# Rewriting the second attention of a four-layer kernel: full banks of transposed scores, two column tiles for the values, batch work inside the heads

## The chip, the cores and the metric

The kernel runs on one core of one Trainium2 chip. The metric is the device time of one execution in microseconds (us); lower is better. Three runs of the kernel before gave 2264.17, 2268.67 and 2269.51 us.

## What is computed

The reference is a chain of four residual layers, each followed by a layer norm, on an input of 4 sequences of 1024 rows of 256 numbers: an attention with one head, a mixture of experts, a second attention with eight query heads that share one key and one value head, and a gated feed-forward net.

```python
x = _layernorm(x + _L0_attn_ref(x, ...))
x = _layernorm(x + _L0_ffn_ref(x, ...))     # 8 experts, 2 per row
x = _layernorm(x + _L1_attn_ref(x, L1_attn_Wk, L1_attn_Wv, L1_attn_Wq, L1_attn_Wp, L1_attn_bp))
x = _layernorm(x + _L1_ffn_ref(x, ...))

def _L1_attn_ref(x, Wk, Wv, Wq, Wp, bp):
    ...
    k = x @ Wk
    v = x @ Wv
    q = jnp.einsum('btc,qcd->bqtd', x, Wq)
    wei = jnp.einsum('bqtd,bsd->bqts', q, k) * scale
    wei = jnp.where(causal, wei, -jnp.inf)
    wei = jax.nn.softmax(wei, axis=-1)
    out = jnp.einsum('bqts,bsd->btqd', wei, v)
    return out.reshape(b, t, -1) @ Wp + bp
```

Only this second attention, `heads_phase`, is changed. A head's dimension is 32, the rows of a sequence make 8 tiles of 128, and there are 4 batches (sequences) of 8 heads, 32 heads in all.

## The kernel before

The program runs four phases one after another: the first attention with the router, the experts (`moe_phase`), `heads_phase`, and `ffn_phase`. Inside `heads_phase` the work of each engine is written out in its own block, in a fixed order, and the engines wait for each other on semaphores; no scheduler reorders anything. The first and the last batch are written out, the two in the middle run in a loop (`each_sequence`).

A head takes two passes over its causal scores.

- **Rows (for the maximum).** `scores` (L1553, L1554) multiplies a tile of queries with the keys up to the diagonal, 128 to 1024 columns wide, and adds the mask by a bf16 matmul, into one of two PSUM tiles `S` of two banks each. VectorE takes the negative maximum of each row (`row_max`, L1853). When all eight are there, `transpose_max` (L1560) turns the 128x8 maxima, `max_rows` (L1861, L1863) splits them into two 8x128 pieces, a rounded one and its remainder, and two small DMAs (L1484, issued by GpSimd) put them into rows 96 and 97 of the head's `q_rows`, beside the three 32-row pieces of the queries that `stack` (L1472) has brought there. Three `q_rows` buffers take turns.
- **Transposed scores.** `scores_T` (L1573, mask L1576) multiplies a tile of keys with the queries of a half (512 columns). The rows of the maxima meet rows of ones in `k_rows`, so the maximum is already subtracted. There are 12 pieces a head, (half, key tile), 128 to 512 columns wide, through two one-bank PSUM tiles `ST`; ScalarE takes the exponential (L1718) of each piece into one of three `prob` buffers, and `weigh` (L1591) multiplies it with the values as f32 into `O[half]`. `v1` is 128 columns wide: 32 of values and 96 of ones, so that the sums of the softmax stand beside the result.

`copy_out` (L1681, L1682) brings each half's result and sums to SBUF, four ScalarE copies a head, and `normalise` (L1870, L1871) takes reciprocals of the sums, 32 times repeated over the partitions, and multiplies, once for each group of four heads. The row scores of the next head stand between the pieces of this one (`SCORES_AT`). At the end of a batch stand the next batch's transposes, query and key projections (`transpose_rows` L1601, `three` L1516 to L1518, `project_q`), the values' transposes (L1631), and the output projection of the last batch (`project_out`, L1611). The layer norms' last step (L1756) is on VectorE. `check` and `compare` (L1698, L1828) test one 32nd of the feed-forward weights in each head and belong to the next phase's choice of precision.

Of the kernel before, what the change touches and what calls it, by code (L numbers as in the profile page):

```python
# [6 lines left out]
F32 = mybir.dt.float32  # L7
# [6 lines left out]
P = 128  # L14
# [1271 lines left out]
def heads_phase(nc, x1_in, results, route, wkv3, wq, wp, bp_row, ident_dram, mask_dram, maskT_dram, x3_out,  # L1286
                batches, ffn_weights, flag):
# [8 lines left out]
    HALVES = SEQ // BANK  # L1296
    PER = BANK // P
    HD = wkv3.shape[2] // 4
    HEADS = D // HD
    QB = 3  # L1300
    HEADS_IN = [len(range(n, HEADS, QB)) for n in range(QB)]
    CHECK = ffn_weights.shape[1] // (batches * HEADS)
    SCALE = float(D) ** -0.5
    with ExitStack() as ctx:
# [10 lines left out]
        def sem(n):  # L1315
# [14 lines left out]
        x2 = sb("x2", [P, NT, D])  # L1330
        res = sb("res", [P, NT, D])
        x2T_hi, x2T_lo = (sb(n, [P, KD, SEQ], F32R) for n in ("x2T_hi", "x2T_lo"))
        kvT = sb("kvT", [P, SEQ])
        k_rows = sb("k_rows", [P, SEQ], F32R)
# [3 lines left out]
        nmax = sb("nmax", [P, NT])  # L1338
        nmT_hi, nmT_lo = (sb(n, [NT, P], F32R) for n in ("nmT_hi", "nmT_lo"))
        sums = sb("sums", [P, KD, SEQ])  # L1340
        att = sb("att", [P, KD, SEQ])
        z = sb("z", [P, NT, D])
        st, stA = (sb(n, [P, NT, 6]) for n in ("st", "stA"))
        mv, mvA = (sb(n, [P, NT, 2]) for n in ("mv", "mvA"))
        rstd, var, tmp = (sb(n, [P, NT]) for n in ("rstd", "var", "tmp"))
# [4 lines left out]
        miss = sb("miss", [P, HEADS])  # L1350
        misses = sb("misses", [P, 1])
# [4 lines left out]
        unread = sb("unread", [1, 1])  # L1356
        out_row = sb("out_row", [P, NT, D])
        S = [psum(f"S{n}", [P, SEQ]) for n in range(2)]
        ST = [psum(f"ST{n}", [P, BANK]) for n in range(2)]
        O = [psum(f"O{n}", [P, BANK]) for n in range(HALVES)]  # L1360

        names = ("const_in setup padded x1_in rows_ready x2_done res_done t_ps t_hi t_lo kv_ps kv_sb k_hi k_lo v_ps "
                 "v_done q_ps q_hi q_lo s_ps mx nm_ps nm_hi nm_lo st_ps ex pv_ps o_used att_done pr_ps z_done chain x3_done "
                 "x3_st st_done stA_done "
                 "check_hi compared miss_done total_ps flag_done").split()
        (const_in, setup, padded, x1_ld, rows_ready, x2_done, res_done, t_ps, t_hi, t_lo, kv_ps, kv_sb, k_hi, k_lo, v_ps,
         v_done, q_ps, q_hi, q_lo, s_ps, mx, nm_ps, nm_hi, nm_lo, st_ps, ex, pv_ps, o_used, att_done, pr_ps, z_done, chain,
         x3_done, x3_st, st_done, stA_done, check_hi, compared, miss_done, total_ps, flag_done) = (sem(n) for n in names)
        y_in = [sem(f"y_in{t}") for t in range(NT)]
        nm_in = [sem(f"nm_in{n}") for n in range(QB)]  # L1370
        q_in = [sem(f"q_in{n}") for n in range(QB)]
        check_in = [sem(f"check_in{n}") for n in range(2)]
        unwatched = {n.engine: sem(f"unwatched{q}") for q, n in
# [4 lines left out]
        PADDED = 3 + 2 * HALVES  # L1378


        chunks = [(half, t) for half in range(HALVES) for t in range(PER * (half + 1))]
        NCH = len(chunks)

        TILES_AT = {1: (0, 1), 2: (2, 3), 3: (4, 5), 4: (6,), 5: (7,)}
        NORMALISE_AT = 6

        SCORES_AT = {0: (0, 1, 2), 1: (3, 4), 2: (5,), 3: (6,), 4: (7,)}
        MAX_AT = 6

        ROWS_AT = {0: 0, 1: 1}  # L1390
        Q_AT = {3: 0, 5: 1}
        PIECE = SEQ // 4

        OUT_EARLY = 4
        assert HEADS == 8 and NT == 8

        by_gpsimd = [*y_in, *nm_in, *q_in]
# [12 lines left out]
        def each_sequence(eng, body):  # L1410

            body(0, False, True)
            with eng.Fori(1, batches - 1) as b:
                body(b, True, True)
            body(batches - 1, True, False)

        def of_head(b, h):

            return HEADS_IN[h % QB] * b + h // QB + 1

        @block.sync
        def _(sp):
# [645 lines left out]
```

## Time and profile before

| what | value |
|---|---|
| runs shown | 2264.17, 2268.67, 2269.51 us (median 2268.67) |
| the profiled execution | 2262.59 us, span 2260.9 us |
| mean granted TensorE clock | 0.924 |
| TensorE (PE) busy | 1931.5 us, 85% of the span |
| VectorE (DVE) busy | 1276.3 us, 56% |
| ScalarE (ACT) busy | 711.2 us, 31% |
| GpSimd (POOL) busy | 427.3 us, 19% |
| first and last transposed score of `heads_phase` start | 910.44 and 1507.4 us |

The busy share is an average over four phases with different limits, so the stretch of `heads_phase`, some 650 us from 860 to 1529 us, has to be read by itself: which engine's work ends each wait there, how long one head takes, and what the time between two batches consists of. A row of the timeline gives a start, a duration, the engine, the line, the operation with the tiles that it writes and reads, and how often it was repeated. A TensorE duration holds the time in its pipeline, so starts are compared with starts. An f32 matmul leaves two records, an fp32r or bf16 one a single record.

### The profile page before, as it was taken

To read this page: it belongs to the slowest core of one execution; us is meant where nothing else is said; L and a number is where in the kernel's file an instruction comes from. 1 tells how busy PE (TensorE), PEld (TensorE's weight loads), DVE (VectorE), ACT (ScalarE), POOL (GpSimd) and SP (SyncE) were. 2 spreads that over 40 slices of the span, in tenths; PEclk is the share of its full clock that TensorE was granted. 3 is DMA by queue.
4 is the path that set the end of the run, shared out by engine and by line. 5 is a ranking of instruction groups with operands and counts; after the bars stand their busy time and mean duration, and the time that the engine had idled before them with its cause. 6 is when DMAs were issued, how large, how long until landed. Compare 5 with 4: busy or idle time off the path is not lost. (4 is left out here: it accounts for less than half of the span.)

```text
span 2260.9 us, 32665 instructions
## 1 busy us (share of the span) xinstructions
PE 1931.5 (85%) x10598; PEld 1543.1 (68%) x10599; DVE 1276.3 (56%) x2884; ACT 711.2 (31%) x1302; POOL 427.3 (19%) x404
## 2 busy tenths in 40 slices
PE   5988718888888992997997998984999999999996
PEld 4877618888888992555555555543778788788785
DVE  2566526666666566577676677563355355355353
ACT  2332202222222321453552553544222122122121
POOL 0033342222222003412312302101011011011010
PEclk9989859999999996999998999996999999999998
DMA  4112232222222113212321311205200000000000
GB/s 149 57 68 81 69 114 94 74 75 74 74 77 77 40 43 120 76 44 62 88 60 37 95 32 41 73 7 173 74 19 10 10 19 10 9 19 10 10 10 11
DMA packets 75538, 129.13 MB, mean 57 GB/s; under 512 B 9265, under 2 KB 58673, under 8 KB 73777
## 3 DMA queue, kind: packets, MB, share of 16 engines
q1 hardware_dynamic: 51040, 70.76, 9.7%
q0 software_dynamic: 14336, 47.50, 7.1%
q10 hardware_dynamic: 10064, 9.70, 1.2%
q8 instruction: 45, 0.74, 0.1%
q14 instruction: 53, 0.43, 0.1%
HBM read 80.49 MB, written 34.60 MB: 51 GB/s over the span
## 5 line engine op out<-in xcount | busy, mean ns | idle before, releaser
L1591 PE MATMUL mO<-mprob,mv 128*128 128x512 f32 (+3 forms) x768 | 333.3, 523 | 4.5 <-ACT mprob L1718 4.3
L1718 ACT ACTIVATE mprob<-mST 128x512 f32<-128x512 f32 (+3 forms) x384 | 183.3, 490 | 302.7 <-PE mST L1576 214.2
L1248 ACT ACTIVATE eh<-epsH,ebias 128x256 f32<-128x256 f32 x288 | 136.8, 475 | 407.0 <-PE epsH L1212 352.7
L192 PE MATMUL fmm<-fha,fh 128*128 128x512 f32 x1024 | 244.6, 398 | 12.1 <-ACT fh L287 6.6
L1853 DVE TENSOR_REDUCE mnmax<-mS 128x1 f32<-128x128 f32 (+7 forms) x256 | 188.0, 756 | 108.2 <-PE mS L1554 107.7
L192 PE MATMUL fmm<-fhb,fh 128*128 128x512 f32 x1024 | 242.0, 396 | 1.7 <-ACT fh L287 1.7
L1573 PE MATMUL mST<-mq_rows,mk_rows 128*128 128x512 f32 (+3 forms) x384 | 239.9, 635 | 3.0 <-DMA mq_rows<-mnmT_lo 3.0
L192 PEld LDWEIGHTS fmm<-fha,fh 128*128 128x128 f32 x1024 | 192.2, 189 | 64.5 <-ACT fh L287 7.1
L192 PEld LDWEIGHTS fmm<-fhb,fh 128*128 128x128 f32 x1024 | 191.5, 188 | 48.3 <-ACT fh L287 2.2
L327 ACT ACTIVATE fg<-fmm,fscl 128x512 f32<-128x512 f32 x128 | 88.0, 688 | 385.2 <-PE fmm L192 385.2
L277 POOL TENSOR_TENSOR fha<-fg,fha 128x512 fp32r<-128x512 f32 x64 | 82.5, 1290 | 603.9 <-ACT fha L297 603.9
L1273 DVE TENSOR_TENSOR eh_lo<-eh,eh_hi 128x256 fp32r<-128x256 f32 x288 | 157.2, 546 | 9.9
L1553 PE MATMUL mS<-mk_rows,mq_rows 96*128 96x512 f32 (+3 forms) x384 | 126.6, 402 | 31.4 <-DVE mnmax L1853 26.4
L1591 PEld LDWEIGHTS mO<-mprob,mv 128*128 128x128 f32 x768 | 124.0, 197 | 31.6 <-ACT mprob L1718 16.8
L1271 DVE CAST eh_hi<-eh 128x256 fp32r<-128x256 f32 x288 | 108.5, 377 | 47.6 <-ACT eh L1248 47.0
L192 PE MATMUL fmm<-fxT,fw 128*128 128x512 f32 x512 | 122.2, 398 | 4.9 <-ACT fw L287 4.9
L1224 PE MATMUL epsY<-first_expert,eh_hi 128*128 128x256 f32 x576 | 113.2, 294 | 12.1 <-DVE eh_lo L1273 11.9
L1212 PE MATMUL epsH<-exT_hi,first_expert 128*128 128x256 f32 x576 | 109.8, 290 | 12.9 <-issue 10.8
L398 DVE CAST fha<-fg 128x512 fp32r<-128x512 f32 x64 | 27.3, 427 | 163.9 <-ACT fg L327 163.9
L1573 PEld LDWEIGHTS mST<-mq_rows,mk_rows 128*128 128x128 f32 x384 | 75.0, 195 | 60.8 <-issue 36.3
L192 PEld LDWEIGHTS fmm<-fxT,fw 128*128 128x128 f32 x512 | 96.5, 190 | 28.3 <-ACT fw L287 5.3
L398 DVE CAST fhb<-fg 128x512 fp32r<-128x512 f32 x64 | 27.3, 427 | 149.3 <-ACT fg L327 149.3
(277 smaller groups left out, 4092.9 us busy)
## 6 DMA issues: line engine op xcount, KB each, us to landing
first_expert<-expert_weights_dram POOLq DMA_DIRECT2D x8, 2048.0 KB, 8.0
mchecked<-ffn_weights_dram SPq DMA_DIRECT2D x32, 352.0 KB, 3.0
fstaged<-ffn_weights_dram SPq DMA_DIRECT2D x20, 512.0 KB, 3.9
ex<-slots_dram SPq DMA_DIRECT2D x37, 256.0 KB, 2.6
results_dram<-ey ACTq DMA_DIRECT2D x37, 256.0 KB, 2.1
mq_rows<-mq_hi POOLq DMA_DIRECT2D x64, 128.0 KB, 2.6
axs<-xT_dram SPq DMA_DIRECT2D x4, 1024.0 KB, 7.1
axin<-x_dram SPq DMA_DIRECT2D x4, 1024.0 KB, 6.2
```

The costliest lines, as they stand in the source:

```text
L192: last = nc.tensor.matmul(ps, w, rhs[q][:, k, :], start=(k == 0 and q == 0), stop=(k == K - 1 and q == parts - 1))
L327: nc.scalar.activation(out_m, mm[m % 4][:], ACT.Gelu, scale=scl[:, 2 + layer, m:m + 1]).then_inc(gelu_done[layer], 1)
L1212: last = nc.tensor.matmul(psH[m % 4][:], w1(w[b], k, m), v[:, k, :], start=(k == 0 and n == 0), stop=(k == KD - 1 and n == 2))
L1224: last = nc.tensor.matmul(psY[n][:], v[:, k, n * P:(n + 1) * P], w2(w[b], k), start=(k == 0 and q == 0), stop=(k == KF - 1 and q == 2))
L1248: nc.scalar.activation(h[:, m % 4], psH[m % 4][:], ACT.Relu, bias=bias[:, b, m:m + 1]).then_inc(h_act, 1)
L1271: nc.vector.tensor_copy(h_hi[:, m], h[:, m % 4]).then_inc(h_hi_done, 1)
L1273: nc.vector.tensor_tensor(h_lo[:, m], h[:, m % 4], h_hi[:, m], ALU.subtract).then_inc(h_done, 1)
L1553: nc.tensor.matmul(s[:, c:c1], q_rows[h % QB][:3 * HD, tile(i)], k_rows[:3 * HD, c:c1], start=True, stop=True)
L1573: last = nc.tensor.matmul(ST[c % 2][:, off:], k_rows[:, tile(t)], q_rows[h % QB][:, half * BANK + off:(half + 1) * BANK], start=True, stop ...
L1591: nc.tensor.matmul(O[half][:, off:], v1[:, t, :], prob[c % 3][:, off:], start=(t == 0), stop=True, skip_group_check=(t > 0)).then_inc(pv_p ...
L1718: nc.scalar.activation(prob[c % 3][:, off:], ST[c % 2][:, off:], ACT.Exp).then_inc(ex, 1)
L1853: nc.vector.tensor_reduce(nmax[:, i:i + 1], S[i % 2][:, :(i + 1) * P], X, ALU.max, negate=True).then_inc(mx, 1)
```

## The change

`heads_phase` is rewritten. What it computes stays. Seven things differ.

- **Nine full banks.** The 36 causal 128x128 blocks of a head's transposed scores are packed into nine full banks of 512 columns (before: 12 pieces of 128 to 512). The query tiles are reordered, `TILE = (0, 3, 4, 7, 6, 5, 2, 1)`, so that the blocks of a key tile are neighbours and both halves of four places hold 18 blocks. A head has 9 exponentials of 512 columns into one `prob` of 4608 columns; two of these take turns by head.
- **Two column tiles.** `v1` is 64 columns wide (32 of values, 32 of ones). The first four places go to partitions 0 to 63 of the head's bank of `O`, the last four to partitions 64 to 127, as separate f32 matmuls (L1680, L1684) on two 128x64 tiles of the array, side by side in the order. A head's `weigh` is in three groups: key tiles 0 and 1, tiles 2 and 3, and tiles 4 to 7 in the next head.
- **Order in a head.** TensorE runs bank 0, row tile 7, bank 1, the last head's tiles 4 to 7, bank 2, row tile 6 and so on; row tiles go from wide to narrow, and the maxima's transpose stands behind bank 7.
- **Batch work inside heads.** The `S` tiles become a ring of slots in one written order: besides the 8 row tiles and the maxima of a head, slots are taken for the other query group in head 0, the last batch's output projection in heads 1 and 2 (pairs of row tiles), the next batch's transposes in head 5, queries and keys in head 6, values in head 7. `k_rows`, `v1`, `x2` and `att` are doubled.
- **Sums.** One ScalarE copy a head brings `O` to `stage`; four DMAs of the SP queue move two rows of sums into `compact` and the results into `att`; VectorE inverts a 64x64 tile for four heads, GpSimd writes it to DRAM and reads it back spread over 32 partitions.
- **Queues.** The query and maxima DMAs move from GpSimd's queue to SP's.
- **Layer norms.** The last step moves to ScalarE (`normalise_x2`, `normalise_x3`). All 32 heads are written out; there is no loop.

The diff, cut to its core:

```diff
-        chunks = [(half, t) for half in range(HALVES) for t in range(PER * (half + 1))]
+    TILE = (0, 3, 4, 7, 6, 5, 2, 1)
+    blocks = [(t, place) for t in range(NT) for place in range(begin[t], end[t])]
+    NB = len(blocks) // PER
...
-        v1 = sb("v1", [P, NT, P])
-        prob = [sb(f"prob{n}", [P, BANK]) for n in range(3)]
+        v1 = [sb(f"v1{n}", [P, NT, 2 * HD]) for n in range(2)]
+        prob = [sb(f"prob{n}", [P, NB * BANK]) for n in range(2)]
...
-                nc.tensor.matmul(O[half][:, off:], v1[:, t, :], prob[c % 3][:, off:], start=(t == 0), stop=True,
-                                 skip_group_check=(t > 0)).then_inc(pv_ps, 1)
+                for t in range(first, last + 1):
+                    a, c = begin[t] * P, at[t] * P
+                    width = BANK - a
+                    nc.tensor.matmul(O[n % 2][:2 * HD, a:], v1[b % 2][:, t, :], prob[n % 2][:, c:c + width],
+                                     start=(t == 0), stop=True, skip_group_check=(t > 0)).then_inc(pv_ps[0], 1)
+                    if end[t] > PER:
+                        c, width = c + width, (end[t] - PER) * P
+                        nc.tensor.matmul(O[n % 2][2 * HD:, :width], v1[b % 2][:, t, :], prob[n % 2][:, c:c + width],
+                                         start=(t == 0), stop=True, skip_group_check=(t > 0)).then_inc(pv_ps[1], 1)
...
+                scores_T(n, 0)
+                row(n + 1, 7)
+                scores_T(n, 1)
+                if n:
+                    weigh(n - 1, 4, 7)
+                scores_T(n, 2)
+                row(n + 1, 6)
+                if h == 0:
+                    queries(b, 1)
+                if b and h in (1, 2):
+                    project_out(b - 1, 2 * h - 2)
...
+                scores_T(n, 7)
+                transpose_max(n + 1)
+                weigh(n, 0, 1)
+                scores_T(n, 8)
+                weigh(n, 2, 3)
...
+            for n in range(TOTAL):
+                check_load(n)
...
+                if n:
+                    unstage(n - 1)
+                if n + 2 < TOTAL:
+                    stack(n + 2)
+                if n + 1 < TOTAL:
+                    max_in(n + 1)
...
-                nc.scalar.activation(att[rows, h // PER, cols], O[half][:HD, :], ACT.Copy)
-                nc.scalar.activation(sums[rows, h // PER, cols], O[half][HD:2 * HD, :], ACT.Copy).then_inc(o_used, 1)
+                nc.scalar.activation(stage[n % 2][:], O[n % 2][:], ACT.Copy).then_inc(o_used, 1)
...
-                link(nc.vector.reciprocal(sums[:, group, cols], sums[:, group, cols]))
+                nc.vector.reciprocal(compact[:], compact[:]).then_inc(inverted, 1)
```

**TensorE, the values of a head.** `mO` is the bank of results, `mv` the values, `mST` the transposed scores, `mS` the row scores; the sizes are output partitions by columns. Before, in the second half of a head, each piece is weighed as one 128-wide matmul, with the scores of the next piece between:

```order
L1560 MATMUL mS0<-mident,mnmax 8x128
L1591 MATMUL mO1<-mprob0,mv1 128x512
L1573 MATMUL mST0<-mq_rows0,mk_rows 128x512
L1576 MATMUL mST0<-mmaskT_bf,mident_bf 128x128
L1591 MATMUL mO1<-mprob1,mv1 128x512
L1573 MATMUL mST1<-mq_rows0,mk_rows 128x384
L1576 MATMUL mST1<-mmaskT_bf,mident_bf 128x128
L1591 MATMUL mO1<-mprob2,mv1 128x512
L1573 MATMUL mST0<-mq_rows0,mk_rows 128x256
```

Now, from the maxima's transpose on:

```order
L1645 MATMUL mS0<-mident,mnmax0 8x128
L1680 MATMUL mO1<-mprob1,mv10 64x512
L1684 MATMUL mO1<-mprob1,mv10 64x512
L1680 MATMUL mO1<-mprob1,mv10 64x384
L1684 MATMUL mO1<-mprob1,mv10 64x512
L1660 MATMUL mST1<-mq_rows1,mk_rows0 128x128
L1664 MATMUL mST1<-mmaskT_bf,mident_bf 128x128
L1660 MATMUL mST1<-mq_rows1,mk_rows0 128x256
L1664 MATMUL mST1<-mmaskT_bf,mident_bf 128x128
L1660 MATMUL mST1<-mq_rows1,mk_rows0 128x128
L1664 MATMUL mST1<-mmaskT_bf,mident_bf 128x128
L1680 MATMUL mO1<-mprob1,mv10 64x384
```

Each 128-wide matmul became one on the upper and one on the lower tile, in turn, and they stand in groups of three or four behind the maxima instead of one by one between the pieces of scores.

**TensorE, the start of a head.** The next rows follow, from the change:

```order
L1660 MATMUL mST0<-mq_rows2,mk_rows0 128x512
L1664 MATMUL mST0<-mmaskT_bf,mident_bf 128x128
L1635 MATMUL mS1<-mk_rows0,mq_rows0 128x512 x2
L1637 MATMUL mS1<-mmask_bf,mident_bf 128x128
L1660 MATMUL mST1<-mq_rows2,mk_rows0 128x512
L1680 MATMUL mO1<-mprob1,mv10 64x256
L1684 MATMUL mO1<-mprob1,mv10 64x256
L1680 MATMUL mO1<-mprob1,mv10 64x128
L1684 MATMUL mO1<-mprob1,mv10 64x256
L1680 MATMUL mO1<-mprob1,mv10 64x128
```

Here the 1024-wide row tile of the next head comes first, and the last head's tiles 4 to 7 stand ahead of the second row tile.

**The queue of the maxima.** Before, GpSimd's queue in a late head of a batch (its maxima, the queries of two heads on, the next head's maxima):

```order
L1484 DMA mq_rows1<-mnmT_hi 1x8x128
L1484 DMA mq_rows1<-mnmT_lo 1x8x128
L1472 DMA mq_rows0<-mq4_hi 32x1024 x2
L1472 DMA mq_rows0<-mq4_lo 32x1024
L1484 DMA mq_rows2<-mnmT_hi 1x8x128
L1484 DMA mq_rows2<-mnmT_lo 1x8x128
```

Now SP's queue in a head:

```order
L1484 DMA mchecked<-ffn_weights_dram 128x704
L1473 DMA mcompact<-mstage1 8x1x64 x2
L1477 DMA matt0<-mstage1 32x512 x2
L1452 DMA mq_rows1<-mq4_hi 32x1024 x2
L1452 DMA mq_rows1<-mq4_lo 32x1024
L1458 DMA mq_rows0<-mnmT_hi 1x8x128
L1461 DMA mq_rows0<-mnmT_lo 1x8x128
```

The two small DMAs that the next head's bank 0 waits for are now the last of ten in a head's turn of one queue, behind the results of the head before and the queries of two heads on.

## Rows read from the trace of the kernel before

**Rows 1.** Stages by engine: length, busy (count), clock, DMA share, GB/s; one batch

```profile
1065.00:1220.00 155.00, 140.67 (x590) 83.30 (x591) 105.13 (x215) 73.94 (x142) 33.70 (x51) 0.94 0.24 65
```

**Rows 2.** Timeline, 1127 to 1148 us, TensorE in one plain head

```profile
1127.58 0.27 PE L1560 MATMUL mS<-mident,mnmax 128*8 128x128 f32 x1
...
1133.76 0.31 PE L1553 MATMUL mS<-mk_rows,mq_rows 96*128 96x128 f32 x1
...
1133.95 0.36 PE L1553 MATMUL mS<-mk_rows,mq_rows 96*128 96x256 f32 x1
...
1139.78 0.63 PE L1553 MATMUL mS<-mk_rows,mq_rows 96*128 96x512 f32 x2
...
1140.32 1.08 PE L1591 MATMUL mO<-mprob,mv 128*128 128x512 f32 x2
...
1141.46 1.02 PE L1591 MATMUL mO<-mprob,mv 128*128 128x512 f32 x2
...
1142.55 0.27 PE L1560 MATMUL mS<-mident,mnmax 128*8 128x128 f32 x1
1142.66 1.02 PE L1591 MATMUL mO<-mprob,mv 128*128 128x512 f32 x2
```

**Rows 3.** TensorE's waits, 850 to 1550 us: total us, times, longest

```profile
PE mS L1553 <- DVE mnmax L1853: 26.4, 12, 5.2
```

**Rows 4.** Timeline between two batches: projections, their copies, the output projection

```profile
1181.34 1.04 PE L1601 MATMUL mS<-mident,mx 128*128 128x128 f32 x8
...
1187.21 0.39 PE L1517 MATMUL mS<-mx2T_lo,mwq_hi 128*128 128x512 f32 x1
1187.44 0.39 PE L1518 MATMUL mS<-mx2T_hi,mwq_lo 128*128 128x512 f32 x1
...
1193.76 1.02 ACT L1690 ACTIVATE mq_hi<-mS 128x1024 fp32r<-128x1024 f32 x1
...
1194.81 1.22 DVE L1819 SCALAR_TENSOR_TENSOR mq_lo<-mS,mq_hi 128x1024 fp32r<-128x1024 f32 x1 [3.71 <-ACT mq_hi L1690]
...
1213.59 1.08 PE L1611 MATMUL mO<-mwp,matt 128*128 128x256 f32 x4
1214.33 0.65 PE L1553 MATMUL mS<-mk_rows,mq_rows 96*128 96x512 f32 x2
```

**Rows 5.** Groups by line (the page; widest form alone): the row maxima

```profile
L1853 DVE TENSOR_REDUCE mnmax<-mS 128x1 f32<-128x128 f32 (+7 forms) x256 | 188.0, 756 | 108.2 <-PE mS L1554 107.7
...
L1853 DVE TENSOR_REDUCE mnmax<-mS 128x1 f32<-128x1024 f32 x31 | 37.9, 1223 | 0.0
```

**Rows 6.** Timeline, 1207 to 1222 us: four row maxima back to back

```profile
1215.09 3.88 DVE L1853 TENSOR_REDUCE mnmax<-mS 128x1 f32<-128x640 f32 x4
```

**Rows 7.** Timeline, 906 to 911 us, TensorE: maxima turned, first transposed scores

```profile
907.01 0.38 PE L1560 MATMUL mS<-mident,mnmax 128*8 128x128 f32 x1 [1.32 <-DVE mnmax L1853]
910.44 0.79 PE L1573 MATMUL mST<-mq_rows,mk_rows 128*128 128x512 f32 x1 [3.05 <-DMA mq_rows<-mnmT_lo]
```

**Rows 8.** DMA issues: KB each, median us to landing

```profile
mq_rows<-mq_hi POOLq DMA_DIRECT2D x64, 128.0 KB, 2.6
```

**Rows 9.** Timeline, 1127 to 1148 us, VectorE: a tile's residual, to the next tile's

```profile
1128.51 0.46 DVE L1774 SCALAR_TENSOR_TENSOR mx<-my,mweight_now,mx 128x256 f32<-128x256 f32 x1
...
1129.87 0.47 DVE L1774 SCALAR_TENSOR_TENSOR mx<-my,mweight_now,mx 128x256 f32<-128x256 f32 x1
```

**Rows 10.** Timeline, 1496 to 1553 us: the phase's end

```profile
1507.79 1.02 PE L1591 MATMUL mO<-mprob,mv 128*128 128x256 f32 x4
...
1510.13 1.75 DVE L1870 RECIPROCAL msums<-msums 128x256 f32<-128x256 f32 x1 [0.59 <-ACT msums L1682]
...
1514.94 7.11 PE L1611 MATMUL mO<-mwp,matt 128*128 128x256 f32 x24 [2.87 <-DVE mz L1838]
...
1523.00 0.64 DVE L1748 BATCH_NORM_AGGREGATE mmv<-mst 128x2 f32<-128x6 f32 x8
...
1526.30 2.67 DVE L1756 TENSOR_SCALAR mout_row<-mz,mmv,mrstd 128x256 f32<-128x256 f32 x8
...
1529.00 0.40 SPq L1429 DMA_DIRECT2D x_dram<-mout_row  x1
```

More of the change, by code:

```diff
@@ L1445, in _ @@
+            unstage(TOTAL - 1)
+            store(batches - 2)
             store(batches - 1)
@@ new lines, in scores_bank, with turned @@
+            def scores_bank(key):
+                n = SLOT[key]
+                assert n == taken[0], (key, n, taken[0])
+                taken[0] += 1
+                if n >= 2:
+                    pe.wait_ge(s_free, PRIMED + n - 1)
+                return S[n % 2]
+            def turned(b, k):
+                s = scores_bank(("turned", b, k))
+                pe.wait_ge(x2_done, PRIMED + NT * (b + 1))
+                for t in range(NT):
+                    last = nc.tensor.transpose(s[:, tile(t)], x2[b % 2][:, t, tile(k)], ident[:])
+                last.then_inc(s_ps, 1)
@@ new lines, in keys, with values @@
+            def keys(b):
+                s = scores_bank(("keys", b))
+                pe.wait_ge(s_free, released(("turned", b, KD - 1)))
+                for c in range(2):
+                    for k in range(KD):
+                        last = three(s[:, bank(c)], (wkv_hi[:, k, :], wkv_lo[:, k, :]),
+                                     (x2T_hi[:, k, bank(c)], x2T_lo[:, k, bank(c)]), k == 0, k == KD - 1)
+                last.then_inc(s_ps, 1)
+            def values(b):
+                s = scores_bank(("values", b))
+                pe.wait_ge(kv_sb, PRIMED + b + 1)
+                for t in range(NT):
+                    last = nc.tensor.transpose(s[:, tile(t)], kvT[:, tile(t)], ident[:])
+                last.then_inc(s_ps, 1)
@@ new lines, in project_out @@
+            def project_out(b, p):
+                s = scores_bank(("out", b, p))
+                pe.wait_ge(att_done, PRIMED + 8 * b + 4 + p + 1)
+                pair = TILE[2 * p:2 * p + 2]
+                for place in range(2 * p, 2 * p + 2):
+                    half = int(TILE[place] > min(pair)) * D
+                    for k in range(KD):
+                        last = nc.tensor.matmul(s[:, half:half + D], att[b % 2][:, k, tile(place)], wp_sb[:, k, :], start=(k == 0),
+                                                stop=(k == KD - 1))
+                last.then_inc(s_ps, 1)
@@ L1660, in _ @@
-            each_sequence(pe, sequence)
-            pe.wait_ge(o_used, PRIMED + HALVES * HEADS * batches)
-            for i in range(NT):
-                project_out(batches - 1, i)
-            pe.wait_ge(miss_done, PRIMED + 2 * batches)
-            nc.tensor.matmul(ST[0][:1, :1], misses[:], ones[:], start=True, stop=True).then_inc(total_ps, 1)
+            turned(0, 0)
+            turned(0, 1)
+            queries(0, 0)
+            keys(0)
+            values(0)
+            for i in reversed(range(NT)):
+                row(0, i)
@@ L1667, in _ @@
+            weigh(TOTAL - 1, 4, 7)
+            for p in range(len(OUT_PAIRS)):
+                project_out(batches - 1, p)
+            pe.wait_ge(miss_done, PRIMED + 1)
+            nc.tensor.matmul(ST[0][:1, :1], missed[:], ones[:], start=True, stop=True).then_inc(total_ps, 1)
         @block.scalar
@@ L1734, in _ @@
+            copy_out(TOTAL - 1)
+            for t in range(NT):
+                normalise_x3(batches - 1, t)
         @block.vector
```

915 lines of the change are left out of this document (480 added, 435 removed).

## Prediction, made before the changed kernel ran

> **What bounds the kernel now.** I read the stage table first, then one head on TensorE's timeline, then who ends TensorE's waits, then the stretch between two batches, and last the phase's end. One batch in the middle of the second attention takes 155 us, with TensorE busy 140.67, VectorE 105.13 and ScalarE 73.94 at a granted clock of 0.94 [rows 1]. The maxima's transposes of two following heads start at 1127.58 and 1142.55: a plain head takes 14.97 us, and TensorE's rows leave no gap in it [rows 2]. The reader should see that a 512-wide value matmul and a 512-wide piece of scores together take 1.14 us (1140.32 to 1141.46), and the next pair 1.09 [rows 2], while a 512-wide fp32r matmul follows the one before it after 0.23 [rows 4]. So the f32 value matmul costs 0.86 to 0.91 us for 512 columns, I take 0.22 for a block of 128, and the 36 blocks of a head 7.9 us: over half of the head is `weigh`. TensorE waits for the row maxima only 12 times, 26.4 us in all [rows 3]. Eight heads make 119.8 us; the other 35 us of a batch are the step from one batch to the next, where each projection is followed by a ScalarE copy (1.02) and a VectorE difference (1.22) [rows 4].
>
> **The values.** In place of 36 blocks one after another there are 18 on each of two column tiles. A block leaves two records of 0.11 us each (half of 0.22). The records start in order, and one tile's two records follow each other, so the second record of the upper matmul runs beside the first of the lower one. Counted in records of one block, tiles 0 and 1 take 20 in place of 30, tiles 2 and 3 take 13 in place of 22, tiles 4 to 7 take 13 in place of 20: 46 in place of 72, 5.1 us in place of 7.9. That is the forecast; the bounds are 36 records (4.0 us, both tiles always full) and 72 (7.9 us, no overlap), since nothing in this trace runs two column tiles at once. I take the overlap because the two matmuls use different output partitions and different weights, and choose 46 as what remains when they start in order. The three groups mean six changes of tile shape a head. The nearest row is the maxima's transpose, 8 columns wide: the next matmul starts 0.11 us after it [rows 2], hardly more than its 128 columns need, so I take 0.05 a change, 0.3 a head, with 0.2 as the upper bound (below). The Trainium skill (TensorEngine Tiling (Array Packing), Key Properties) says that tiles load and multiply in parallel, but also that a change of tiling mode drains TensorE; by the first half the sum is mine, by the second the upper bound would hold.
>
> **A plain head after.** TensorE and VectorE now hand over twice, so I add along that chain.
> - TensorE: banks 0 to 2 (3 x 0.23 and a mask, 0.77), the two widest row tiles (0.54 each, 1139.78 to 1140.32 [rows 2], 1.08), tiles 4 to 7 (1.43): 3.28.
> - VectorE: the other seven row maxima, back to back, since two `S` slots keep it fed. All eight take 8 x 0.756 = 6.05 and the widest 1.22 [rows 5], so 4.83 by their durations; at the pace of four back to back (3.88 for 3328 columns [rows 6]) 3584 columns take 4.18. I take the middle, 4.5, and with the hand-over and the transpose (0.11) 4.7. TensorE's remaining rows and banks 3 to 7 fit beside it.
> - TensorE: tiles 0 and 1 (2.2), bank 8 (three small pieces with masks at some 0.19 as from 1133.76 to 1133.95 [rows 2], 0.6), tiles 2 and 3 (1.43): 4.23. Beside it runs the way of the maxima to the next head's bank 0. It took 3.43 (907.01 to 910.44 [rows 7]), so it is covered with 0.9 to spare; without the cover it would be the term.
> - Six changes of shape: 0.3.
>
> The sum is 12.5 us against 14.97. ScalarE needs nine exponentials and two copies, under 8 us, and is off the path; the three copies a head and the 32 long reciprocals (1.75 each [rows 10]) that go were beside TensorE's work and give nothing directly. VectorE's other work of a head (two tiles of residual at 1.36, 1128.51 to 1129.87 [rows 9], and the comparison, about 1) lies behind the maxima, where it has some 4.6 us.
>
> **Batch work inside the heads.** A slot put between row tiles delays the later maxima by its TensorE time, ScalarE copy, VectorE step and about 0.15 of hand-overs, less the one maximum that runs meanwhile (1.0, or 0.75 at the second place). With the durations of [rows 4]: a query group is 12 x 0.23 + 1.02 + 1.22 + 0.15 - 1.0 = 4.2 (head 0, and again in head 6); keys 2.8 + 2 x 1.02 + 1.22 + 0.2 - 0.75 = 5.5 (head 6); the two sets of transposes (eight take 1.04) 2.4 and 2.7 (head 5); values 0.5 (head 7); a pair of output tiles, 2 x 0.74 on TensorE (1213.59 to 1214.33) and 0.7 on VectorE, 1.3 and 1.6, so 2.9 in each of heads 1 and 2. Head 1 also waits for the inverted sums: two DMAs in series, each at least 2.6 to land [rows 8] and four to issue, come back about 7 us after the inversion, 1.9 too late. In head 3 VectorE gets 8.4 us behind the maxima (residual 2.7, statistics 3.3 as in 1523.00 to 1526.30 [rows 10], four tile statistics and the comparison), 2.8 more than its cover with the slack at the next row tile. A middle batch adds 4.2 + 4.8 + 2.9 + 2.8 + 5.1 + 9.7 + 0.5 = 30.0, against 35 between batches now; the first 20.9 (no output of a batch before it), the last 11.9 (nothing ahead): 92.8 for four. So this move alone gives little: the same hand-overs stand in line inside the heads.
>
> **The end.** From the last value matmul (1507.79 + 1.02) to the store (1529.00) are 20.2 us [rows 10]. After: tiles 4 to 7 and the copy 2.3, DMAs to `compact` 3.5, inversion 0.5, out to DRAM and back 7.7, first product 0.45, four pairs at this stretch's pace (7.11 for six tiles [rows 10], 2.37 a pair) 9.5, the sum 0.7, eight statistics that now wait for all pairs 2.9, the layer norm's statistics 3.3, eight ScalarE steps 3.1: 34. So 13 us are lost. The start has the same steps in the same order; I cost it at nothing.
>
> **The sum.** Before, from the first transposed score (910.44) to the last value matmul (1508.8): 598.4 us. After: 31 heads at 12.5 are 387.5, the last one about 10, the batch work 92.8: 490.3. That is 108 less; with the end 95 less. On the profiled execution, 2262.6, this gives 2167.6. The median of the runs shown is 6.1 above that execution, so the forecast for a median is **2173 us**. About 0.3% (7 us) is what a measurement of this kernel can tell from no change.
>
> **The rivals.**
> - *The column tiles overlap better, and VectorE keeps the faster pace.* 36 records save 1.1 a head, the maxima at 4.18 another 0.3, in 31 heads 43 us: 2130. Speaks for it: widths on the two tiles nearly match. Against: in-order starts, and the maxima's way then has no room left to hide in.
> - *The maxima come late.* They are now the last of ten DMAs on SP's queue, behind three of 128 KB; if they land only with those, up to 2.6 us more [rows 8], less 0.9 of room: 1.7 x 31 = 53 us, 2226. Against it: those three are issued before the maxima are ready in most heads.
> - *The two tiles do not run side by side*, so the change does not do what it says. 72 records: 2.86 more in 31 heads, 89, of which some 4 fall where VectorE is late anyway: 2258. The Trainium skill (TensorE: Matmul & The Clock Gate, Part 3) has weight loads overlap running matmuls only where the row group differs, and both tiles use all rows; against that stands the next sentence's row. In a pair of 1.09 to 1.14 us [rows 2] three weight loads leave no time of their own.
> - *Slower: no overlap, and each change of shape waits until the array is empty.* A matmul's record is longer than its pace, 0.27 against 0.11 for the maxima's transpose [rows 2]; six changes at 0.2 in place of 0.05 are 0.9 a head, 28 us on top of the last case: 2286. It decides from the point where the three groups with their changes take more than 5.4 + 3.1 = 8.5 us a head, since 95 us over 31 heads is 3.1. For it: nothing here shows such a change at 64 columns. Against: the 0.11.
>
> **How the numbers follow.** I give the forecast (2150 to 2195, as hand-overs and VectorE's pace vary) 0.62, the better overlap 0.10, late maxima 0.13, no overlap 0.08, no overlap with drains 0.07. The range from 2130 to 2235 takes in the first three and leaves out the last two. Faster: the first three and half of the fourth, 0.89; same 0.04; slower 0.07.
>
> **What would show it.** The lower tile's L1684 records should start while L1680's run, and a group of tiles 0 and 1 should take near 2.2 us. The maxima's transposes (L1645) of plain heads (heads 1 and 2 of the first batch, 3 to 7 of the last) should follow each other after 12.5 us, each ended by VectorE's last row maximum, and bank 0 should not wait for a DMA. Head 6 should be the longest, by some 9.7 us. From the last value matmul to the store there should be about 33 us. Wrong would be: L1684 starting only when L1680 has ended, bank 0's wait ended by the maxima's DMA, or plain heads over 15 us.

## The result, and the profile after

The changed kernel takes 2205.46 us (median of four runs, 2200.61 to 2209.06), the kernel before 2268.87 on the same chip: a ratio of 0.9723, 95% interval 0.9699 to 0.9748. So 63 us are gained, where 95 were forecast; 2205 lies inside the range and 32 us above the predicted time. The profiled execution has a span of 2207.4 us against 2260.9.

One plain head (head 3 of the first batch) on TensorE's timeline, with VectorE's row maxima; it answers to [rows 2]:

```profile
954.75 0.27 PE L1645 MATMUL mS<-mident,mnmax 128*8 128x128 f32 x1 [0.18 <-DVE mnmax L1938]
954.95 0.64 PE L1680 MATMUL mO<-mprob,mv 128*64 128x512 f32 x1
954.95 0.64 PE L1684 MATMUL mO<-mprob,mv 128*64 128x512 f32 x1
...
956.81 0.33 PE L1660 MATMUL mST<-mq_rows,mk_rows 128*128 128x128 f32 x1
...
957.57 0.54 PE L1680 MATMUL mO<-mprob,mv 128*64 128x384 f32 x1
...
959.01 0.50 PE L1660 MATMUL mST<-mq_rows,mk_rows 128*128 128x512 f32 x1
...
960.39 0.43 PE L1680 MATMUL mO<-mprob,mv 128*64 128x256 f32 x1
...
961.62 0.50 PE L1660 MATMUL mST<-mq_rows,mk_rows 128*128 128x512 f32 x1
...
962.38 0.23 PE L1637 MATMUL mS<-mmask_bf,mident_bf 128*128 128x128 bf16 x1
...
962.65 4.64 DVE L1938 TENSOR_REDUCE mnmax<-mS 128x1 f32<-128x896 f32 x7 [1.21 <-PE mS L1637]
...
967.43 0.27 PE L1645 MATMUL mS<-mident,mnmax 128*8 128x128 f32 x1 [0.18 <-DVE mnmax L1938]
```

The first records of the two tiles (L1680 upper, L1684 lower) start at the same hundredth of a microsecond. The groups last 1.86 us (954.95 to 956.81), 1.44 and 1.23. VectorE's seven maxima take 4.64 and release the next transpose. This head is 12.68 us long, the other plain ones (heads 1 and 2 of the first batch, 3 to 6 of the last) 12.67 to 12.80; before it was 14.97, and 12.5 was forecast.

The second half of a middle batch, by stages (length, busy time and count of PE, PEld, DVE, ACT and POOL, granted clock, DMA share, GB/s). Each stage runs from the maxima's transpose of one head to that of the next and holds the work written in heads 4, 5, 6 and 7; of before, [rows 1] holds 155 us of a batch, not all of it (see below):

```profile
1103.35:1119.28 15.93, 13.82 (x74) 8.00 (x75) 13.98 (x44) 9.24 (x19) 0.00 (x0) 0.90 0.31 72
1119.28:1139.48 20.20, 17.61 (x91) 10.29 (x91) 11.69 (x23) 9.02 (x15) 12.52 (x16) 0.83 0.52 141
1139.48:1163.57 24.09, 19.76 (x98) 11.77 (x99) 10.91 (x18) 9.09 (x15) 13.00 (x14) 0.93 0.41 120
1163.57:1178.83 15.26, 14.88 (x83) 8.25 (x83) 10.58 (x35) 8.78 (x19) 0.00 (x0) 0.89 0.10 27
```

A plain head is at a granted clock of 1.00 (2.4 GHz); none of these is. What that looks like, from TensorE's timeline in the first two of these stages:

```profile
1113.93 0.62 PE L1635 MATMUL mS<-mk_rows,mq_rows 96*128 96x512 f32 x2 [1.63 <-DVE mnmax L1938]
...
1119.28 0.37 PE L1645 MATMUL mS<-mident,mnmax 128*8 128x128 f32 x1
1119.59 1.12 PE L1680 MATMUL mO<-mprob,mv 128*64 128x512 f32 x1
1119.59 1.12 PE L1684 MATMUL mO<-mprob,mv 128*64 128x512 f32 x1
1120.49 1.06 PE L1680 MATMUL mO<-mprob,mv 128*64 128x512 f32 x1
...
1123.06 0.33 PE L1660 MATMUL mST<-mq_rows,mk_rows 128*128 128x128 f32 x1
...
1125.26 0.49 PE L1660 MATMUL mST<-mq_rows,mk_rows 128*128 128x512 f32 x1
```

TensorE waits 1.63 us, and from about 1116 its records get longer; the value matmul that lasted 0.64 above lasts 1.12. Its first group takes 3.47 us in place of 1.86, and from the transpose to bank 0 it is 5.98 in place of 4.26 (954.75 to 959.01). That is the half clock (1.2 GHz): the granted clock is 1.00 until 1116 and 0.50 from there to 1121. Heads 6 and 7 begin the same way (5.91 and 5.96).

TensorE's waits in 905 to 1400 us show where it idles (total us, times, longest), answering to [rows 3]:

```profile
PE mS L1635 <- DVE mq_lo L1918: 9.3, 7, 1.3
PE mS L1635 <- DVE mk_rows L1926: 7.8, 3, 2.6
PE mS L1635 <- DVE mx2T_lo L1913: 7.1, 6, 1.6
...
PE mST L1660 <- DMA mq_rows<-mnmT_lo: 3.4, 2, 3.1
```

These are the next batch's queries, keys and transposes, which stand between the row tiles. The maxima's DMA, a rival's suspect, makes up 3.4 us, and 3.1 of them at the first head, where nothing covers it.

The end, from the last value matmul (1439.64, answering to [rows 10]):

```profile
1439.64 0.38 PE L1680 MATMUL mO<-mprob,mv 128*64 128x128 f32 x2
...
1443.24 0.55 DVE L1958 RECIPROCAL mcompact<-mcompact 64x64 f32<-64x64 f32 x1 [7.49 <-issue]
...
1453.06 1.43 DVE L1967 TENSOR_TENSOR matt<-matt,minverse 128x256 f32<-128x256 f32 x4 [9.23 <-DMA minverse<-inverse_dram]
1453.63 8.98 PE L1695 MATMUL mS<-mwp,matt 128*128 128x256 f32 x32 [13.61 <-DVE matt L1967]
...
1469.63 4.04 ACT L1802 ACTIVATE mz<-mz,mminusZ,mrstdZ 128x256 f32<-128x256 f32 x8 [28.97 <-DVE mminusZ L1863]
```

From 1440.02 to 1473.67 are 33.7 us; forecast were 34, and before 20.2.

**Where the time went, in the profiled pair.** From the first transposed score (915.5) to the last value matmul: 524.5 us, forecast 490.3, so 34.2 more. Counted between maxima's transposes, 31 heads take 509.8, which is 31 x 12.68 = 393.1 and 116.8 of batch work (25.7, 38.3, 38.7 and 14.1 by batch). Against the forecast that is 5.6 more in plain heads, 24.0 more in batch work (92.8 forecast) and 4.7 more in the last head. The start loses 5.1 (915.5 against 910.44 [rows 7]), of which 1.5 lie ahead of the phase's first transpose (885.49 against 883.97); the end is 0.3 better. Together 39 us; forecast less measured in the spans is 95 - 53.5 = 41.5, so some 2 us lie in the rest of the program.

Counted the same way, the 31 heads of before take 583.33 us (907.01 to 1490.35): 31 x 14.97 = 464.1 and 119.3 of batch work. So of the 73.9 us won between the first score and the last value matmul, 71.0 come from the plain heads, 2.5 from the batch work and 0.4 from the last head. The two middle batches of before, from the maxima's transpose of a first head to that of the next:

```profile
1053.66:1219.03 165.37, 144.88 (x613) 86.36 (x613) 113.61 (x225) 74.92 (x144) 40.68 (x57) 0.94 0.23 63
1219.03:1379.70 160.67, 143.17 (x613) 85.30 (x613) 113.65 (x225) 75.03 (x144) 40.75 (x57) 0.95 0.22 58
```

They take 165.4 and 160.7 us. The 155 us of [rows 1], which the prediction took for a batch, is a stretch that starts 11 us into it. So beside eight plain heads a middle batch had 45.6 and 40.9 us, not 35; now it has 38.3 and 38.7.

My theory from here (A): the tiles' overlap gives the gain of a plain head, and batch work is dear because its hand-overs stand between row tiles and because the waiting TensorE then loses its full clock.

### The profile page after: what moved, and what is told of

Same layout as the page of the kernel before. It is cut to its first block and busy times, and to the rows that moved or that the text cites. A ratio compares the mean times of both kernels' runs of the same rounds, so it can differ in the third digit from the quotient of the medians.

```text
span 2207.4 us, 32001 instructions
## 1 busy us (share of the span) xinstructions
PE 1867.1 (85%) x10886; PEld 1506.1 (68%) x10887; DVE 1188.3 (54%) x2753; ACT 665.9 (30%) x1166; POOL 373.0 (17%) x312
## 5 line engine op out<-in xcount | busy, mean ns | idle before, releaser
L1938 DVE TENSOR_REDUCE mnmax<-mS 128x1 f32<-128x1024 f32 (+7 forms) x256 | 186.8, 755 | 114.9 <-PE mS L1637 111.4
L1768 ACT ACTIVATE mprob<-mST 128x512 f32<-128x512 f32 x288 | 171.7, 597 | 246.6 <-PE mST L1664 189.3
L1660 PE MATMUL mST<-mq_rows,mk_rows 128*128 128x256 f32 (+3 forms) x480 | 161.6, 392 | 7.0 <-DMA mq_rows<-mnmT_lo 3.4
L1635 PE MATMUL mS<-mk_rows,mq_rows 96*128 96x512 f32 (+3 forms) x384 | 135.1, 409 | 32.0 <-DVE mq_lo L1918 9.3
L1684 PE MATMUL mO<-mprob,mv 128*64 128x256 f32 (+3 forms) x448 | 159.1, 486 | 0.0
L1680 PE MATMUL mO<-mprob,mv 128*64 128x384 f32 (+3 forms) x512 | 158.4, 445 | 0.0
L1660 PEld LDWEIGHTS mST<-mq_rows,mk_rows 128*128 128x128 f32 x480 | 92.1, 205 | 64.4 <-issue 44.8
```

The source lines that it names most:

```text
L1635: nc.tensor.matmul(s[:, c:c1], q_rows[n % QB][:3 * HD, tile(PLACE[i])], k_rows[b % 2][:3 * HD, c:c1], start=True, stop=True)
L1660: last = nc.tensor.matmul(s[:, c:c + len(places) * P], k_rows[b % 2][:, tile(t)], q_rows[n % QB][:, places[0] * P:(places[-1] + 1) * P], s ...
L1680: nc.tensor.matmul(O[n % 2][:2 * HD, a:], v1[b % 2][:, t, :], prob[n % 2][:, c:c + width], start=(t == 0), stop=True, skip_group_check=(t ...
L1684: nc.tensor.matmul(O[n % 2][2 * HD:, :width], v1[b % 2][:, t, :], prob[n % 2][:, c:c + width], start=(t == 0), stop=True, skip_group_check ...
L1768: nc.scalar.activation(prob[n % 2][:, m * BANK:(m + 1) * BANK], ST[(NB * n + m) % 2][:], ACT.Exp).then_inc(ex, 1)
L1938: nc.vector.tensor_reduce(nmax[n % 2][:, PLACE[i]:PLACE[i] + 1], s[:, :(i + 1) * P], X, ALU.max, negate=True).then_inc(s_free, 1)
```

## Experiments

All ratios are to the kernel before on the same chip. "31 heads" is the time from the first to the last maxima's transpose (509.8 in the changed kernel).

**1. One column tile (e6_onetile).**

```diff
-                        nc.tensor.matmul(O[n % 2][2 * HD:, :width], v1[b % 2][:, t, :], ...
+                        nc.tensor.matmul(O[n % 2][:2 * HD, :width], v1[b % 2][:, t, :], ...
+            nc.vector.memset(O[0][2 * HD:, :], 1.0)
+            nc.vector.memset(O[1][2 * HD:, :], 1.0)
```

> The changed kernel with the second matmul of each pair (L1684) written to the same column tile and the same partitions as the first: same shapes, same count, same order, so the upper half of the result is lost and the lower half mixed (the computation after it works on wrong numbers). Theory A (two column tiles work at the same time): the sum of the three groups rises from about 4.1 us to 72 records x 0.11 = 7.9 us, 3.8 a head; plain heads from 12.68 to 16 to 16.5, and the time by 31 x 3.5 = 100 to 118 us, to some 2315 us. Rival (the tiles give nothing, the narrower blocks and the order do): same within 0.3%.

Measured: 2310.44 us, ratio 1.0201 (1.0184 to 1.0218); plain heads 16.33, 31 heads 608.1. One head's first group on TensorE's timeline:

```profile
960.37 1.07 PE L1680 MATMUL mO<-mprob,mv 128*64 128x512 f32 x2
961.28 1.02 PE L1684 MATMUL mO<-mprob,mv 128*64 128x512 f32 x2
962.14 0.81 PE L1680 MATMUL mO<-mprob,mv 128*64 128x384 f32 x2
962.78 1.02 PE L1684 MATMUL mO<-mprob,mv 128*64 128x512 f32 x2
963.74 0.33 PE L1660 MATMUL mST<-mq_rows,mk_rows 128*128 128x128 f32 x1
```

Now one follows the other, and the group takes 3.37 us in place of 1.86. The overlap is worth 3.65 us a plain head. Without it the change would have been slower than before: 16.33 against 14.97 a head.

**2. The written order of the two tiles (e1_turn).**

```diff
                 for t in range(first, last + 1):
                     nc.tensor.matmul(O[n % 2][:2 * HD, a:], ...
+                for t in range(first, last + 1):
                     if end[t] > PER:
                         nc.tensor.matmul(O[n % 2][2 * HD:, :width], ...
```

> In each group of value matmuls all matmuls of the upper column tile are written first, then all of the lower one; nothing else changes. Theory A (the two tiles run side by side, and that is where the plain head's gain comes from): the records of L1680 and its partner no longer start in pairs; the groups of a head, 1.86 + 1.34 + 1.22 us in the changed kernel, become about 72 records x 0.11 = 7.9 us, so a plain head takes some 3.5 us more than 12.68, about 16, and the time rises by about 31 x 3.5 = 108 us, to some 2315 us. Rival (the two tiles never help each other, the gain comes from the narrower blocks and the new order of the head alone): the same 2205 us within 0.3%, plain heads at 12.7.

Measured: 2231.25 us, ratio 0.985 (0.9833 to 0.9866); plain heads 13.38, so 0.70 more and not 3.5. Both theories missed, and the timeline shows why: L1680 is the upper tile, L1685 the lower, written two and two in the first group, four and three in the last.

```profile
944.05 0.64 PE L1680 MATMUL mO<-mprob,mv 128*64 128x512 f32 x1
944.06 0.64 PE L1685 MATMUL mO<-mprob,mv 128*64 128x512 f32 x1
944.53 0.59 PE L1680 MATMUL mO<-mprob,mv 128*64 128x512 f32 x1
944.54 0.59 PE L1685 MATMUL mO<-mprob,mv 128*64 128x512 f32 x1
944.96 0.49 PE L1680 MATMUL mO<-mprob,mv 128*64 128x384 f32 x1
...
949.61 0.97 PE L1680 MATMUL mO<-mprob,mv 128*64 128x256 f32 x5
950.31 0.43 PE L1685 MATMUL mO<-mprob,mv 128*64 128x256 f32 x1
950.42 0.38 PE L1680 MATMUL mO<-mprob,mv 128*64 128x128 f32 x2
...
951.54 0.50 PE L1660 MATMUL mST<-mq_rows,mk_rows 128*128 128x512 f32 x1
```

A matmul leaves two records. The lower tile's first matmul starts at 944.06, ahead of the upper tile's second (944.96), which is written before it. So with two matmuls a tile the written order does not matter. With four upper ones ahead the lower tile's first starts at 950.31, when five of their eight records have started: ahead of the fourth matmul, but 0.70 late, and the group takes 1.93 in place of 1.23: all of the 0.70. This run therefore did not take the overlap away (number 1 did). The Trainium skill (TensorE: Matmul & The Clock Gate, Part 3) has matmuls start strictly in program order; here the order of starts differs from it across the two column tiles.

**3. The queue of the maxima (e3_sp).**

```diff
+                if n + 2 < TOTAL and (n + 2) % PER:
+                    stack(n + 2)
                 if n:
                     unstage(n - 1)
-                if n + 2 < TOTAL:
+                if n + 2 < TOTAL and (n + 2) % PER == 0:
                     stack(n + 2)
```

> On SP's queue the stacking of the head after the next goes ahead of the unstaging of the head before (except where the stack waits for the next batch), so that the two DMAs of the low maxima no longer stand behind the stack. Theory A (the maxima's DMAs end about together with TensorE's own group and cost almost nothing): same within 0.3%, plain heads 12.6 to 12.7 us. Rival (maxima late on SP's queue decide the head): the low maxima are issued some 0.75 us earlier, plain heads fall to about 12.2 to 12.4 and the time by 31 x 0.3 to 0.5 = 9 to 15 us.

Measured: 2212.09 us, ratio 0.9756 (0.974 to 0.9773); plain heads 12.66 to 12.77, as in the changed kernel. The maxima's DMAs went out 0.67 us after the transpose instead of 1.76 (944.55 after 943.88; 943.71 after 941.95), and bank 0 still starts 4.25 us after the transpose (948.13 after 943.88; 4.26 above). So the maxima on the queue do not decide a plain head. The interval touches that of the changed kernel. In the profile head 1 of three batches is longer (21.1 to 21.5 us in place of 17.5 to 18.6, 9.7 in all, of which other heads give back 3.9); in the second batch VectorE waits 3.05 us there for the inverted sums instead of 1.23; why they come later was not taken apart.

**4. TensorE kept busy in the waits (e2_warm).**

```diff
+            def busy(n, count):
...
+                for _ in range(count):
+                    nc.tensor.matmul(O[n % 2][:], wq_hi[:, 0, :P], ...
...
                 scores_T(n, 3)
+                if more and h == 4:
+                    busy(n, 6)
```

> 33 matmuls 512 columns wide (of the query weights, into the result bank that is free at that moment, so their values are never used) are added a batch where TensorE idles for a hand-over of the next batch: 6 in head 4, 4 and 8 in head 5, 5 and 10 in head 6, not in the last batch. The computation gains these 99 useless matmuls and nothing else. Theory A (the idle TensorE loses its full clock, and what follows runs at half of it): from the maxima's transpose of heads 5, 6 and 7 to bank 0 takes about 4.4 us again in place of 5.9 to 6.0, the granted clock of those heads rises from 0.83 to 0.93 to 0.97 or more, and a batch loses 4 to 7 us: 12 to 20 us in all, about 2188 us. Rival (the hand-overs themselves are the whole excess, the clock costs nothing): no change or up to 5 us slower from matmuls that stand in the way.

Measured: 2197.04 us, ratio 0.9699 (0.9683 to 0.9715), whose interval still touches that of the changed kernel. The medians differ by 8.4 us, less than the 12 to 20 expected; the two profiled executions differ by 13.0, and in them the 31 heads take 494.8, 15.0 less. The same four stages as above:

```profile
1100.49:1115.70 15.21, 14.21 (x80) 8.09 (x81) 13.97 (x44) 9.12 (x19) 0.00 (x0) 1.00 0.28 65
1115.70:1133.72 18.02, 17.21 (x102) 10.88 (x103) 11.67 (x23) 9.41 (x16) 11.21 (x14) 1.00 0.57 157
1133.72:1156.17 22.45, 21.61 (x114) 14.05 (x114) 10.91 (x18) 8.89 (x14) 13.82 (x15) 1.00 0.46 136
1156.17:1169.72 13.55, 13.17 (x82) 7.94 (x83) 10.57 (x35) 8.78 (x19) 0.00 (x0) 1.00 0.12 31
```

All four are at 1.00 and take 69.2 us in place of 75.5, although TensorE does more. The hand-overs are the same; the 6.3 us are the clock. Number 5 gives a second witness in which nothing was added at this place: its stage of head 5 in the same batch ran at 1.00 and took 17.74 us, where the changed kernel ran at 0.83 and took 20.20.

```profile
1116.09:1133.83 17.74, 14.42 (x90) 8.76 (x91) 11.69 (x23) 9.13 (x15) 11.13 (x14) 1.00 0.59 158
```

**5. The start (e7_start).** `busy` is that of number 4.

```diff
+            busy(0, 70)
             turned(0, 0)
             turned(0, 1)
+            busy(0, 8)
             queries(0, 0)
```

> 78 useless matmuls 512 columns wide (query weights by themselves, into a result bank not yet in use) are added to the changed kernel once: 70 before the first batch's transposes, while TensorE waits for the normalised tokens, and 8 between the transposes and the first queries. Theory A (the 5 us that the start lost come from the first queries at half clock, 0.43 us a matmul, and the wait for all eight normalised tiles): the queries' matmuls follow each other after 0.23 us, and from the first transpose to the first maxima's transpose takes 3 us less (26.5 before this edit); in all 2 to 4 us less, about 2202 us, within what a measurement can tell. Rival (the clock there is set by something else): the pace stays at 0.43 and the time the same or longer by what the added matmuls hold up.

Measured: 2204.79 us, ratio 0.9737 (0.9713 to 0.976), the same time within what can be told. In the profile the first queries follow each other after 0.23 us (891.63, 891.86), where the changed kernel has 0.43 (892.23, 892.66); from the first transpose to the first maxima's transpose it is 22.87 us in place of 26.54. The kernel before takes 23.04 for this way (883.97 to 907.01), so the change lost 3.5 of its 5.1 us here, and the half clock is most of it: the first 13 steps from one projection matmul to the next take 5.68 us where the kernel before needs 3.08. The 3.67 us of this run are not the same sum, since its first transposes run at full clock too, which they did not before the change (16 take 1.97 us in place of 3.64). Why the clock was full there before the change, after a wait of nearly the same length (2.37 against 2.53 us), stays open.

**6. Batch work behind the maxima (e4_behind).** Four kinds of slots leave the place between row tiles:

```diff
-                if h == 0:
-                    queries(b, 1)
...
                 transpose_max(n + 1)
+                if h == 0:
+                    queries(b, 1)
+                if h == 5 and b + 1 < batches:
+                    turned(b + 1, 0)
+                    turned(b + 1, 1)
...
                 weigh(n, 0, 1)
```

> The queries of the batch's second half (head 0), both sets of the next batch's transposes (head 5), its keys (head 6) and values (head 7) are moved from between the row tiles to behind the maxima's transposes, ahead of the values' tiles 0 and 1, where their hand-overs run beside TensorE's value groups. Theory A (in the changed kernel each such slot stands in the chain from row tile to maximum, so its ScalarE copy and VectorE step lengthen the head): the hand-overs leave the chain, a middle batch loses some 8 to 10 us (heads 0, 5 and 6 get 2 to 4 us shorter each), in all 25 to 32 us: about 2177 us. Rival (TensorE's own work and the lost clock are the whole price, the place does not matter): same within 0.3%, or slower by the row tiles that now come later on VectorE.

Measured: 2184.86 us, ratio 0.9649 (0.9628 to 0.9671); 31 heads 487.2. Behind the maxima a slot's own work falls into the stage after its head, so stages are compared in pairs, second batch: heads 5 and 6 together fall from 44.29 to 33.30 us, of which the keys' 2.8 have moved on. But heads 0 and 1 go from 35.09 to 35.72, and head 7 from 15.26 to 18.45, so the gain is 21 us and not 25 to 32. In head 1 the shorter head 0 no longer covers the way of the inverted sums, and the inversion now stands behind the queries' step: VectorE waits 2.26 us for them and TensorE 2.67 for VectorE. In head 7 the keys' step and then the output's statistics stand ahead of the first maximum on VectorE, which starts 12.55 us after the transpose; in a plain head it is 5.46, and the keys' matmuls explain 2.8 of the rest.

**7. The rest of it behind the maxima (e5_place).**

```diff
                 max_rows(n + 1)
+                if b and h == 0:
+                    invert(b - 1, 1)
                 if h == 0:
                     queries_low(b, 1)
+                if b and h in (1, 2):
+                    output(b - 1, 2 * h - 2)
+                    output(b - 1, 2 * h - 1)
...
-                if b and h == 6:
+                if b and h == 5:
                     statistics_x3(b - 1)
```

> The version with the four moved slots, where head 1 (22 to 25 us) and head 7 (18) had grown: now head 0's inversion of the sums goes ahead of the queries' VectorE step, the pairs of output tiles go behind the maxima's transposes of heads 1 and 2 as well, the output's statistics are all in head 4, their last step in head 5 (before: head 6, ahead of the next head's first maximum), the first group's normalisation in head 6, and ScalarE's eight normalisation steps are split between heads 4 and 5. Theory A (only what stands between row tiles, or ahead of the next head's first maximum on VectorE, lengthens a head): head 1 falls to some 15 us, head 7 to 15 to 16, head 4 to 14, a middle batch to 118 to 122 us against 133 to 136 before these moves and 140 in the changed kernel; about 2145 us. Rival (the work itself, wherever it stands, is the price): a batch stays at 132 or more, about 2180 us.

Measured: 2165.21 us, ratio 0.9567 (0.9539 to 0.9596); 31 heads 467.6, a middle batch 124.4 and 127.0. Three of its stages: head 5, head 6 (with the transposes from behind head 5's maxima) and head 7 (with the keys):

```profile
1101.62:1114.77 13.15, 12.40 (x75) 6.97 (x75) 10.56 (x25) 8.91 (x17) 7.39 (x10) 1.00 0.52 137
1114.77:1134.30 19.53, 17.10 (x103) 10.94 (x103) 13.76 (x37) 9.18 (x15) 16.07 (x19) 1.00 0.62 188
1134.30:1149.81 15.51, 15.16 (x86) 9.13 (x87) 9.80 (x17) 10.48 (x20) 0.00 (x0) 1.00 0.21 50
```

The clock is at 1.00 with nothing added. The stage with the keys costs 15.51 - 12.68 = 2.83 us, and 12 matmuls at 0.23 are 2.76: this slot behind the maxima costs TensorE's own time and no more. TensorE's own work of a middle batch (queries 5.5, keys 2.8, transposes 2.1, output tiles 7, values 1) is 18 us wherever it stands, and with eight plain heads 120, inside the 118 to 122 expected. The second batch is 4.5 above that: 2.1 are waits around the queries that still stand between the row tiles of head 6 (0.77 and 1.32), 1.2 are in head 4 (13.90), 0.7 in head 1. In the third batch head 6 takes 22.55 at a clock of 0.92. How the other half of the 20 us to 2145 was made up, the expectation does not say.

**8. The last slot (e8_queries).** The first queries of the next batch go there too, and SP's queue stacks them after the maxima:

```diff
-                first, last = [("queries", b + 1, 0)], [("keys", b + 1)]
+                last = [("queries", b + 1, 0), ("keys", b + 1)]
...
                 if n + 1 < TOTAL:
                     max_in(n + 1)
+                if n + 2 < TOTAL and (n + 2) % HEADS == 0:
+                    stack(n + 2)
```

> The version with all moved slots but one, and now that one as well: the next batch's first queries go behind the maxima's transposes of head 6, ahead of the keys; on SP's queue the stacking of a next batch's first head goes behind the maxima's two DMAs, since it waits for these queries. Theory A (the 6.85 us that head 6 still costs there are 2.1 of transposes and 4.8 of queries with their hand-over between the row tiles): the head with the queries falls from 19.5 to 22.5 to about 15 us and the one after it rises from 15.5 to 18.3, TensorE's pure 2.8; a middle batch falls by 2 to 4 us, to about 122, with the granted clock at 1.00 in every head; in all 6 to 10 us less, about 2157 us. Rival (the stack of the next head now comes too late, and TensorE's first row of head 7 waits for its DMA): the head after the queries takes 20 us or more, and the time stays at 2165 or rises.

Measured: 2160.84 us, ratio 0.9528 (0.9512 to 0.9544); 31 heads 461.4, and middle batches of 122.5 and 125.9. The two stages are 15.06 and 18.26 us in the second batch (17.21 and 19.82 in the third, at 0.90 and 0.91 and not at the 1.00 expected). It is the best version of the study: 105 us under the kernel before, some 45 under the change. The gain over number 7 is about 4 us where 6 to 10 were expected, with intervals that touch.

## Why the prediction was right, and where it was wrong

**The plain head: right in kind, 0.18 us too short, by errors that cancel.** The overlap is there, but full: 38 records of 0.107 us are 4.1 us in place of the 5.1 taken from 46. (Of the two reasons given for it, the different weights are a misreading: both matmuls of a pair load the same tile of `v1`.) The six changes of shape cost 0.12 each in place of 0.05: the three groups (4.53 us) end 0.46 later than their records need, and the matmuls into them start 0.09, 0.12 and 0.07 later than a matmul of unchanged shape would. At each change in three plain heads the next matmul starts 0.07 before the end of the record ahead (an end that the profile models), and 0.16 to 0.19 before it from one full-width matmul to the next. The Trainium skill (TensorEngine Tiling (Array Packing), Key Properties) states both, the parallel tiles and the drain at a change of mode; the rows agree with both, as far as starts can show a drain, and the changes cost 0.74 us a head. The rest of TensorE's first part was 0.5 short (2.34 us against 1.85); VectorE's part with the transpose was 4.9 against 4.7.

**The maxima's DMAs: right.** They are covered in a plain head, and issuing them 1.1 us earlier changed nothing (number 3).

**Batch work inside the heads: this step failed, 92.8 forecast and 116.8 measured.** Each slot was priced with its hand-overs at the durations of [rows 4], all of which were taken at full clock. By stage, over 12.68, in the second batch: head 5 was 5.1 forecast, 7.5 measured and 5.3 where the clock was kept (number 4); head 6 was 9.7, 11.4 and 9.8; head 7 was 0.5, 2.6 and 0.9; head 4 was 2.8, 3.3 and 2.5. So the hand-overs had the right price; what was left out is that a TensorE which waits in them then works at half clock. Number 4 puts 15 of the 24 us there. The rest is small: heads 1 and 2 cost 5.5 and 3.8 where 4.8 and 2.9 were taken, in part because an output tile costs TensorE 0.89 us (number 7: four in 3.55) and not 0.74. The prediction's sentence that this move alone gives little came out (2.5 us over the phase), but by two errors that cancel: its 35 us a middle batch before were 41 to 46, and its 30.0 after became 38.

**The last head: 14.7 us against "about 10".** With no row tiles between them, its banks wait for ScalarE's exponentials (0.33, 0.47, 0.76 and 0.40 us), and its first group of values then runs at half clock: 3.37 us (1433.16 to 1436.53) for 1.86.

**The start, costed at nothing: 5.1 us**, 1.5 of them ahead of its first transpose and the rest mostly half clock (number 5). **The end: right**, 33.7 against 34 (32.5 without its tiles 4 to 7, which lie ahead of the last value matmul), with the way of the inverted sums through DRAM longer than taken (9.3 from 1443.79 to 1453.06, against 7.7) and the DMAs to `compact` shorter.

**The rivals.** "Maxima late" and "no overlap" did not happen. The latter's price was wrong: one tile at a time gives 2310 us and not 2258, so it belonged on the slower side. Of the 52 us between, 32 are those that the forecast lacked anyway; the other 20 are an overlap worth 105 us, since it is full, where 85 were taken. The better overlap did happen on TensorE, yet gave no 2130, since the changes of shape and the clock took it back.

## What to carry to other kernels

- Before batch work is spread into a steady loop, ask at each place what TensorE has to do during its copy and difference. The same queries cost 4.3 us between two row tiles and 2.9 to 3.5 right behind the point where the loop hands over anyway; their matmuls alone take 2.8.
- Price a wait of TensorE twice: its length, and what follows at half clock. The granted clock by stage shows it, and a run that fills the waits with useless matmuls tells the two apart.
- Two 64-wide column tiles that get equal widths halve the time of f32 value matmuls; group them, since each change of shape costs some 0.12 us.

## What the runs showed of the hardware that was not expected

- Matmuls on two column tiles start out of written order: the lower tile's first ran 0.90 us ahead of the upper tile's second, which stood before it (number 2). Of two matmuls ahead it passed the second; of four, only the last, and it started 0.70 us late.
- The clock is not fixed by the program: the same stage with the same work took 17.74 us at 1.00 in one kernel and 20.20 at 0.83 in another (number 4).
